# A quarter of the first sequence's softmax probabilities is transposed by DMA instead of TensorE, with a new order of work on each engine

### What is the reference?

```python
def attn(x, wq, wk, wv, wo):              # x: (2, 2048, 256)
    q, k, v = x @ wq.T, x @ wk.T, x @ wv.T
    q, k = apply_rope(q), apply_rope(k)
    w = softmax(q @ k.T / sqrt(128))      # (2, 2048, 2048)
    return (w @ v) @ wo.T
x = x + layernorm(attn(layernorm(x), ...))
z = layernorm(x)
for _ in range(2):                        # mixture of experts
    z_norm = rmsnorm(z) * norm_w
    cw = gates of the top 2 of softmax(z_norm @ router_w)
    z = z + sum_e cw[e] * ((silu(z_norm @ w1[e]) * (z_norm @ w3[e])) @ w2[e])
x = x + layernorm(z)
```

### Which lines change?

In the first sequence, for tiles 1 to 15, the first 512 of the 2048 probabilities of a row no longer go through TensorE and PSUM. ScalarE writes their high half (fp16) to `probs_split` and scales the fp32 values in place; GpSimd subtracts to make the low half; SyncE issues two DMA transposes of 128x512 fp16 into `pT`. TensorE multiplies these four key blocks after the fp32 ones instead of first. ScalarE and VectorE take the oT halves ahead of the eviction, and GpSimd takes the low half of the third group ahead of its small operations. In the second sequence the scaled rows are stored in another rhythm, VectorE's routing operations are spread over other steps (`expert_starts` in two parts), and the last low half of an expert weight is made by VectorE instead of GpSimd.

```diff
+        probs_split = xT_words[0].bitcast(F16).rearrange("p (l s) -> p l s", l=2)
...
-        FIRST_ROWS = [(), (0,), (1, 2), (3, 4)] + [(i + 1,) if i < NT - 1 else () for i in range(4, NT + 4)]
+        FIRST_ROWS = [()] + [(j,) for j in (0, 1, 2, 3, 4, 5, 6, 7, 8, 10, 12, 14, 15)] + [()] * (NT - 10)
+        MORE_ROWS = {10: (9,), 11: (11,), 12: (13,)}
...
+            for t in range(1, NT):
+                for l in range(2):
+                    if l:
+                        sp.wait_ge(s_split_lo, t)
+                    else:
+                        sp.wait_ge(s_p_hi, 4 * t + 2)
+                        sp.wait_ge(s_pv, t)
+                    sp.dma_start(pT[:, l, 0:512].rearrange("p (g t) -> p g t", g=4), probs_split[:, l, :],
+                                 transpose=True).then_inc(s_split_T, 16)
...
+            def quarter_lo(t):
+
+                pool.wait_ge(s_quarter, t)
+                nc.gpsimd.tensor_tensor(probs_split[:, 1, :], probs[:, 0:512], probs_split[:, 0, :],
+                                        ALU.subtract).then_inc(s_split_lo, 1)
+
+            def normalise(t, splits, rows=(), roots=None):
 
                 i = t % NT
+                if t < NT - 1:
+                    third_lo(t + 1)
                 pool.wait_ge(s_exp, 2 * t + 2)
...
-                if t < NT - 1:
-                    third_lo(t + 1)
                 pool.wait_ge(s_ymv, t + 1)
...
+                if roots:
+                    row_root(4, roots)
+                for j in rows:
+                    first_rows(j)
+                if t < NT - 2:
+                    quarter_lo(t + 2)
                 pool.wait_ge(s_ynorm, t + 1)
...
-                normalise(NT + i, FIRST_SPLITS + 2 * (i + 2) if i < NT - 2 else None)
-                if i == NT - 3:
-                    split(FIRST_SPLITS + 2 * NT)
+                normalise(NT + i, FIRST_SPLITS + 2 * (i + 2) if i < NT - 2 else None, MORE_ROWS.get(i + 3, ()))
...
+            def quarter_hi(t):
+
+                act.wait_ge(s_exp, 2 * t + 1)
+                if not (isinstance(t, int) and t == 1):
+                    act.wait_ge(s_split_T, 32 * (t - 1))
+                nc.scalar.activation(probs_split[:, 0, :], probs[:, 0:512], ACT.Copy, scale=P_SCALE).then_inc(s_p_hi, 1)
+                act.wait_ge(s_p_hi, 4 * t + 2)
+                nc.scalar.activation(probs[:, 0:512], probs[:, 0:512], ACT.Copy, scale=P_SCALE).then_inc(s_quarter, 1)
...
-                if turn:
+                quarter = first and not (isinstance(t, int) and t == 1)
+                if turn and not quarter:
                     p_copy(t - 1, 0)
                     p_copy(t - 1, 1)
...
+                if turn and quarter:
+                    p_copy(t - 1, 1)
+                    quarter_hi(t - 1)
...
+            def last_even_lo():
...
             def step(t, i, new, turn, fin, norm, inside=None, first=False):
+                quarter = first and not (isinstance(t, int) and t == 1)
                 if turn:
-                    for g in range(2):
+                    for g in range(1 if quarter else 0, 2):
...
-                    for kc in range(HALVED):
+                    begin = 4 if quarter else 0
+                    for kc in range(begin, HALVED):
...
+                    if quarter:
+                        pe.wait_ge(s_split_T, 32 * (t - 1))
+                        for kc in range(4):
+                            at = slice(kc * P, (kc + 1) * P)
+                            for k, (lv, lp) in enumerate(((0, 0), (0, 1), (1, 0))):
+                                nc.tensor.matmul(psum_o[:, 0:P], v_tiles[:, kc, lv, :], pT[:, lp, at], start=False, stop=False)
...
-            pe.wait_ge(s_w_lo, NE * NG // SPLITS)
-            pe.wait_ge(s_w_lo_v, NE * NG // SPLITS)
+            pe.wait_ge(s_w_lo, NE * NG // SPLITS - 1)
+            pe.wait_ge(s_w_lo_v, NE * NG // SPLITS + 1)
```

More of the change, by code:

```diff
@@ L304, in sandwich_kernel @@
         s_p_lo = sem("pT_lo")
+        s_quarter = sem("first_quarter_scaled")
+        s_split_lo = sem("first_quarter_lo")
+        s_split_T = sem("first_quarter_turned")
         s_p_third = sem("pT_third_hi")
@@ L510, in tiles_before, with full_tiles @@
             link(ins)
-        def full_tiles_first(dve, link, r):
+        def full_tiles(dve, link, r):
             R = routing[r > 0]
             total, full, start, own, step, shift, tmp = (R.start_f[:, q, :] for q in range(7))
-            rest, rest_rows, rest_start, rest_end = (carried[:, q, :] for q in range(4))
             counted = tok_exp(R.sum)[:, NT - 1, :]
@@ L524, in full_tiles_first, with carried_tiles @@
             link(nc.vector.scalar_tensor_tensor(own, own, 0.0, full, ALU.max, ALU.min))
+        def carried_tiles(dve, link, r):
+            R = routing[r > 0]
+            total, full, start, own, step, shift, tmp = (R.start_f[:, q, :] for q in range(7))
+            rest, rest_rows, rest_start, rest_end = (carried[:, q, :] for q in range(4))
             link(nc.vector.tensor_tensor(rest, total, own, ALU.subtract))
@@ L579, in expert_starts @@
         def expert_starts(dve, link, r):
-            (rest_and_low_tiles_first if r == END else rest_tiles_first if r % B else full_tiles_first)(dve, link, r)
+            if r % B == 0:
+                full_tiles(dve, link, r)
+                carried_tiles(dve, link, r)
+            elif r == END:
+                rest_and_low_tiles_first(dve, link, r)
+            else:
+                rest_tiles_first(dve, link, r)
         def expert_rows_of_tiles(dve, link, r):
@@ L1052, in first_rows @@
                 nc.gpsimd.tensor_tensor(half[:, D : 2 * D], first_row, half[:, 0:D], ALU.subtract).then_inc(s_first_step, 1)
+            def quarter_lo(t):
[3 more added lines that the diff above has]
+            def normalise(t, splits, rows=(), roots=None):
+                i = t % NT
+                if t < NT - 1:
+                    third_lo(t + 1)
+                pool.wait_ge(s_exp, 2 * t + 2)
+                if t:
+                    pool.wait_ge(s_yvar, t)
+                nc.gpsimd.tensor_scalar(eps_part, row_sum[:, 2 * i : 2 * i + 1], row_sum[:, 2 * i + 1 : 2 * i + 2],
+                                        root_eps[:, 0:1], ALU.add, ALU.mult).then_inc(s_eps, 1)
+                pool.wait_ge(s_eps, 2 * t + 1)
+                nc.gpsimd.tensor_tensor(eps_part, eps_part, eps_part, ALU.mult).then_inc(s_eps, 1)
+                pool.wait_ge(s_eps, 2 * t + 2)
+                pool.wait_ge(s_ymv, t + 1)
+                nc.gpsimd.tensor_tensor(y_var, eps_part, y_mv[:, 1:2], ALU.add).then_inc(s_yvar, 1)
+                pool.wait_ge(s_yvar, t + 1)
+                nc.gpsimd.tensor_tensor(y_rstd, y_var, neg_half[:, 0:1], ALU.pow).then_inc(s_yrstd, 1)
+                pool.wait_ge(s_yrstd, t + 1)
+                nc.gpsimd.tensor_scalar(y_shift, y_mv[:, 0:1], y_rstd[:, 0:1], -1.0, ALU.mult, ALU.mult).then_inc(s_yshift, 1)
+                if roots:
[4 more added lines that the diff above has]
+                    quarter_lo(t + 2)
+                pool.wait_ge(s_ynorm, t + 1)
+                nc.gpsimd.tensor_tensor(x_sb[:, tile_of(t)], x_sb[:, tile_of(t)], y_norm, ALU.add).then_inc(s_x1, 1)
+                if splits is not None:
+                    split(splits)
             def row_root(n, tiles):
@@ L1065, in _ @@
             third_lo(0)
+            quarter_lo(1)
             for i in range(NT):
-                normalise(i, None)
-                if 9 <= i < 13:
-                    row_root(4, slice(4 * (i - 9), 4 * (i - 8)))
+                normalise(i, None, roots=slice(4 * (i - 9), 4 * (i - 8)) if 9 <= i < 13 else None)
             first_row_root(pool, 1, slice(0, 12))
@@ L1156, in first_row_of, with step @@
                                      scale=factor[:, 0, bass.ds(j, 1)]).then_inc(s_first_row, 1)
-            def step(t, i, new, turn, fin, norm, split, rows=(), routed=False):
-                if turn:
+            def step(t, i, new, turn, fin, norm, split, rows=(), routed=False, more_rows=(), first=False):
+                quarter = first and not (isinstance(t, int) and t == 1)
+                if turn and not quarter:
                     p_copy(t - 1, 0)
@@ L1168, in step @@
                     nc.scalar.activation(oT[:, 0, :], psum_o[:, 0:P], ACT.Copy, scale=O_SCALE).then_inc(s_o_hi, 1)
+                if turn and quarter:
+                    p_copy(t - 1, 1)
+                    quarter_hi(t - 1)
+                for j in more_rows:
+                    first_row_of(j)
                 if norm:
@@ L1187, in step @@
                             act.wait_ge(s_tp, 4 * (t - 1) + 2 * h + 2)
+                            if quarter and h == 0:
+                                act.wait_ge(s_split_lo, t - 1)
                         nc.scalar.activation(probs[:, h * S // 2 : (h + 1) * S // 2],
@@ L1195, in attention @@
                 step(t0, 0, True, False, False, False, False)
[L1196 to L1202, removed]
```

(82 more changed lines are left out.)

### Where does the old version spend its time?

One profiled execution on the slowest core, in us unless ns is written; L12 is line 12 of the kernel. 1 busy time (PEld: TensorE's weight loads), 2 busy tenths in 40 slices (PEclk: granted clock), 3 DMA queues, 4 the chain that ended last, 5 costly groups with the idle time before them and its releaser, 6 DMA issues.

```text
span 1054.9 us, 22848 instructions
## 1 busy us (share of the span) xinstructions
PE 994.5 (94%) x7306; PEld 687.0 (65%) x7306; DVE 693.5 (66%) x1511; ACT 562.8 (53%) x1107; POOL 564.2 (53%) x742
## 2 busy tenths in 40 slices
PE   7999998989999799999999999999998999999991
PEld 5678786667878567665666755666755666666660
DVE  7889998998988445684434546635469433575557
ACT  4567676668888545433334566335575333333333
POOL 3335566767788764434444366444376444455435
PEclk9999999999999899999999999999999999999996
DMA  9910000000000234323336534447434433774563
GB/s 315 369 35 0 0 0 1 1 6 26 20 16 16 52 95 126 96 71 102 92 92 172 140 94 130 98 110 177 115 106 125 91 91 92 170 175 119 141 186 130
DMA packets 137497, 105.32 MB, mean 100 GB/s; under 512 B 84672, under 2 KB 124224, under 8 KB 137408
## 3 DMA queue, kind: packets, MB, share of 16 engines
q1 hardware_dynamic: 123776, 66.88, 24.4%
q0 software_dynamic: 13632, 37.24, 11.8%
HBM read 54.27 MB, written 31.20 MB: 81 GB/s over the span
## 4 chain that ended last, share of the span: by engine, by line
PE 76%; DVE 14%; ACT 4%; issue 3%; POOL 2%; DMA 1%; another core or an unknown queue 0%; ACTq 0%; DVEq 0%; POOLq 0%; SPq 0%
PE psum_s L915 32%; PE psum_o L2259 16%; PE psum_s L2248 6%; PE psum_s L1693 5%; PE psum_t L1688 4%; PE psum_o L1728 3%; PE psum_o L1733 3%; DVE arena L1449 2%; PE psum_t L749 2%; DVE arena L1429 1%; PE psum_s L1670 1%; ACT arena L1188 1%; PE psum_t L2223 1%; PE psum_o L1740 1%; DVE arena L1444 1%
## 5 line engine op out<-in xcount | busy, mean ns | idle before, releaser
L915 PE MATMUL psum_s<-w_all,arena 128*128 x1704 | 394.4, 381 | 4.1 <-POOL w_all L1007 2.0
L1903 POOL DMA_INDIRECT token_rows<-arena,result_row_of_row x142 | 147.4, 1038 | 300.4 <-ACT arena L2012 296.7
L915 PEld LDWEIGHTS psum_s<-w_all,arena 128*128 128x128 f16 x1704 | 158.5, 98 | 185.3 <-issue 11.6
L2259 PE MATMUL psum_o<-w_all,arena 128*128 x1704 | 209.3, 273 | 9.6 <-DVE arena L2187 9.4
L900 DVE SCALAR_TENSOR_TENSOR arena<-psum_s,gate_scale,arena 128x512 f32<-128x512 f32 x142 | 106.5, 750 | 162.5 <-ACT arena L894 85.1
L2259 PEld LDWEIGHTS psum_o<-w_all,arena 128*128 128x128 f16 x1704 | 165.0, 98 | 54.0 <-issue 14.8
L2187 DVE TENSOR_TENSOR arena<-psum_s,arena 128x512 f16<-128x512 f32 x142 | 97.8, 689 | 131.2 <-ACT arena L2005 109.3
L2012 ACT ACTIVATE arena<-psum_o 128x256 f32<-128x256 f32 x142 | 54.4, 383 | 218.8 <-PE psum_o L2259 215.7
L876 POOL DMA_INDIRECT arena<-sorted_rows,token_of_row x142 | 139.8, 984 | 45.3 <-issue 40.6
L894 ACT ACTIVATE arena<-psum_s,silu_scale 128x512 f32<-128x512 f32 x142 | 97.6, 687 | 107.9 <-issue 51.8
L2005 ACT ACTIVATE arena<-psum_s 128x512 f16<-128x512 f32 x142 | 84.7, 597 | 31.6 <-PE psum_s L2248 23.0
(11 more groups left out here) (320 smaller groups left out, 1336.3 us busy)
## 6 DMA issues: line engine op xcount, KB each, us to landing
arena<-token_rows SPq DMA_DIRECT2D x64, 256.0 KB, 3.8
w_all<-in_L_ffn_w SPq DMA_DIRECT2D x24, 512.0 KB, 10.3
sorted_rows<-w_all SPq DMA_DIRECT2D x24, 256.0 KB
out<-x_sb SPq DMA_DIRECT2D x7, 512.0 KB, 3.1
arena<-sorted_rows,token_of_row POOLq DMA_INDIRECT x142
arena<-arena SPq DMA_TRANSPOSE x142
token_rows<-arena,result_row_of_row POOLq DMA_INDIRECT x142
x_sb<-in_L_attn_x SPq DMA_DIRECT2D x1, 2048.0 KB, 15.0
```

The lines of the kernel that those rows point to most:

```text
L915: last = nc.tensor.matmul(bank, e_xT[:, u, lx * DC + c, :], w_split[:, bass.ds(e * EW + at, FF)], start=(q == 0), stop=(q == 3 * DC - 1))
L1903: nc.gpsimd.indirect_dma_start(rows, bass.IndirectOffsetOnAxis(ap=targets[:, at : at + 1], axis=0), y_row[:, u, :], None).then_inc(s_sent[ ...
L2259: last = nc.tensor.matmul(psum_e, hT[:, lh, c, :], w_split[:, bass.ds(e * EW + at, D)], start=(q == 0), stop=(q == 3 * FC - 1))
```

### How fast was the old version?

| | |
|---|---|
| median of 3 runs | 1055.41 us (1054.48 to 1056.22) |
| the profiled execution, its own time | 1056.6 us |
| its span in the profile | 1054.9 us |
| busy over the span: PE, DVE, ACT, POOL | 94%, 66%, 53%, 53% |
| 68 to 164 us (first sequence), 96 us: PE, DVE, ACT, POOL busy | 96.00, 90.69, 65.19, 54.11 us |
| 215 to 300 us (second sequence), 85 us: the same | 80.33, 79.22, 67.31, 59.81 us |
| DMA share, 68 to 164 us | 0.00 |
| 24 matmuls of probabilities with values (line 1728) in the chain | 1.34 us |
| store of 128 KB (sorted_rows from arena), issue to landing | 1.7 us |
| issue of a plain store at 624.27 us on SyncE's queue | 0.36 us |

### What did the forecast say?

TensorE, never idle in the first sequence's attention at 7.63 us a step, would wait on the DMA path there; VectorE set second-sequence steps near 250 us. Sum: 1055.4 + 1 - 3 - 2 = 1051.4 us, range 1043 to 1061.

### What happened to the run time?

Change in run time: -0.39%.

The changed kernel takes 1050.89 us (median), the kernel before 1055.56 us in the same comparison. The ratio is 0.9961, with a 95% interval of 0.9949 to 0.9973: some 4 us faster. One of the six executions of the changed kernel took 1683.97 us at a granted clock of 0.57 and is left out of the ratio. The two profiled executions span 1054.9 and 1049.0 us, a difference of 5.9 us.

What follows compares the result with a forecast made beforehand.

Steps and rivals of the forecast that it cites:

- three terms: Over the whole kernel: first sequence 1 us later, second sequence 3 us less, experts' first matmul 2 us less.
- a loss of 1 us forecast: First sequence's attention: it ends 1 us later, instead of 6.6 us earlier, as TensorE waits for the DMA transposes.
- TensorE's 7.19 us: First sequence: the step if TensorE stayed busy throughout without four of its eight transposes, a gain of 6.6 us.
- not 0.5: First sequence: TensorE waits 0.5 us a step for the quarter turned by DMA.
- instead of 3.8: First sequence: the low half is ready near 3.8 us after the step's start, behind transposes, eviction, ScalarE copies and GpSimd subtraction.
- not 2.56: First sequence: a DMA transpose lands 2.56 us after the low half is ready, an estimate; 2.05 us are left.
- not 7.70: First sequence: a step becomes 7.70 us with TensorE's wait, against 7.63 us before.
- -3 us forecast: Second sequence: cutting the chain of routing sums in two and spreading rows stored two at a time gains 3 us.
- the long VectorE step at 250 us: Second sequence: steps near 250 us hang on VectorE, one taking 9.07 us, where the chain of routing sums stands.
- -2 us forecast: Experts' first matmul: it waited 1.98 us for GpSimd's last weight split, which VectorE now makes; 2 us less.

### Why was the prediction right in sum, and wrong in its terms?

The forecast was 1051.4 us, 4 us under the time before; measured were 1050.89 us and a ratio of 0.9961. The main cause of the outcome is the smallest-looking part of the change: the last low half of an expert weight is made by VectorE instead of GpSimd. That part alone took 0.9966 of the time before (0.9955 to 0.9978), 3.6 us; taking only it out of the changed kernel left 0.9989. The forecast came to its sum by three terms, of which each was off by 1 to 2 us, in both directions; that the sum fits is luck. Alone the three parts gain 0.8, 1.2 and 3.6 us, more than the 4.1 of the whole, but each is uncertain by over 1 us.

**The first sequence: a loss of 1 us forecast, a gain of 0.8 us measured with this part alone, which cannot be told from none (0.9992, 0.9978 to 1.0005).** The mechanism was right: a step, the work on one tile of 128 queries, cannot fall to TensorE's 7.19 us, because the low half reaches TensorE too late by way of ScalarE, GpSimd and DMA. The sizes were a little off, and with them the sign. The wait was 0.33 us a step, not 0.5: the subtraction ended 3.67 us after the step's start instead of 3.8 (103.31 to 106.98 in the trace; the parts that the forecast names for its 3.8 add up to 3.4), and the low half landed 2.4 us later, not 2.56. So a step is 7.50 us, under the 7.63 before, and not 7.70. The Trainium skill, in "DMA: Bandwidth & Descriptors", section "Anatomy of one DMA — SWDGE (gpsimd) path", fits a DMA issued from GpSimd as 2.0 us plus its bytes over 436 GB/s; an estimate by that page is 2.3 us for 128 KB, and the trace's 2.4 us, for a transpose issued from SyncE and so on another path, lies near it. What the forecast did not have is the end of the sequence, where the last two waits for the transposes are 0.91 and 1.04 us. The last step has no scores that cover the path. In the step before it the low half landed only after 3.18 us; in the kernel with this part alone it was 2.42 us in that step too, and why is open. The steps gain 1.9 us, and 1.2 of them are gone by the second sequence's first scores.

**The second sequence: -3 us forecast, about -1.2 us measured with it alone (0.9989, 0.9977 to 1.0).** That the long VectorE step at 250 us would go was right: 9.07 us became 7.84. Up to the eleventh tile the changed kernel gains 2.5 us on the kernel before. The step that failed is that nothing is given back for spreading the rows: three steps now store two rows, GpSimd has then more to do than TensorE, and steps of 8.30 us instead of TensorE's 7.84 return 1 us. The same steps are in the kernel with this order alone. Of such a step 0.84 us is a GpSimd subtraction that ran slower beside a large VectorE operation (1.52 instead of 0.68 us); without that the step would be about 7.5 us, an estimate that no run tested.

**The last split: -2 us forecast, -3.6 us measured.** The term was read from one wait, the 1.98 us that the first expert matmul stood idle for GpSimd. Of that wait only 0.72 us went, because VectorE's queue now ends it: its last weight operation (0.77 us) stands behind the new one (0.81 us). The step that failed is to price the split by the one wait that names it. The split's 3.1 us held up all that followed in GpSimd's queue, a gather and the layer norm's small operations, and TensorE's next wait, for the projection behind them, fell from 2.28 to 0.60 us. As TensorE still waits there, the earlier start of the first matmul brings nothing by itself in these traces. A kernel in which VectorE makes the half twice shows it: counted from the last attention scores, the first matmul started as late as before (15.77 against 15.72 us), the second half of the tile still 1.97 us earlier (17.83 against 19.80), where it is 2.39 us earlier with the half made once (17.41). In time 1.8 us of the gain stayed (0.9983, 0.9973 to 0.9994).

**What the profiles overstate.** The spans differ by 5.9 us, the medians by 4.7. The kernel before was recorded in an execution in which TensorE ran at 1.2 GHz in the experts' second tile: from that tile's first matmul to the next tile's it took 6.88 us (361.76 to 368.64) against 4.81 after (356.31 to 361.12), and 1 us of the difference came back in the next tile. The 1.1 us that stay about close the gap. As a cause of the measured gain the clock is small: the kernel before with matmuls on constants in TensorE's two waits kept the full clock there and took the time of before (0.9999, 0.9987 to 1.0011). But that interval leaves room for over 1 us. Of the 35 executions of the kernel before beside these runs 16 had a mean granted clock under 0.989, with the split alone on VectorE none of 12; against the other 19 of before its mean is 3.0 us less (1052.45 against 1055.40), against all 35 it is 3.6. So up to some 0.6 us of the gain may go with the clock, an estimate. What stays open is that share, and whether the quarter turned by DMA is worth anything at all.

### What carries over to other kernels?

When one operation on an in-order engine delays another engine, its price is not the one wait that names it: follow that engine's queue behind the operation and see who waits for what stands there. A path that is moved from a full engine to DMA must be checked at the end of the loop as well, where the work that covered its latency is missing. And a wait in a single record, above all one that goes with a lower clock, is worth a second record before it enters a sum.

### What did the runs show of the hardware that was not expected?

GpSimd's operations stretch while VectorE runs its large operations of routing. In the timeline of the changed kernel:

```profile
292.84 1.44 DVE L644 TENSOR_TENSOR arena<-arena,token_numbers 128x1248 f16<-128x1248 f16 x1
...
292.89 2.10 POOL L1068 TENSOR_SCALAR arena<-arena 128x1 f32<-128x1 f32 x1
...
294.20 0.75 DVE L1456 SCALAR_TENSOR_TENSOR w_all<-w_all,scale_g 128x512 f16<-128x512 f32 x1
...
305.24 0.68 POOL L1052 TENSOR_TENSOR arena<-arena 128x256 f16<-128x256 f32 x1
...
309.30 1.41 DVE L651 TENSOR_TENSOR arena<-lane_numbers,lane_of_row 128x1024 f16<-128x1024 f16 x1
...
309.72 1.52 POOL L1052 TENSOR_TENSOR arena<-arena 128x256 f16<-128x256 f32 x1
```

An operation on one value a lane, 0.34 us in the median, takes 2.10 us when it starts 0.05 us after VectorE's, and ends with the VectorE operation that follows (294.95 us); a subtraction of 256 values takes 1.52 instead of 0.68 us. The Trainium skill, in "SBUF — State Buffer", section "Who interferes with whom", says that a VectorE operation with two inputs in SBUF contends with a GpSimd operation that reads SBUF; these rows agree. It is one reason why GpSimd sets the 8.3 us steps there; no run took it away.

TensorE's granted clock fell to 0.50 after 8 us in which it was busy for 3.73, in the record of the kernel before, and stayed at 1.00 after 8 us with 3.25 in the record of the changed kernel with the split given back.
